# Loads of raw A and B moved from SyncE's queue to ScalarE's

**Trace summary.** How to read it: one execution, slowest core, us unless ns; L and a number is a source line. 1 busy time by engine, 2 the same in 40 slices (tenths; PEclk the granted TensorE clock), 3 DMA queues, 4 the chain that set the end, 5 groups by cost and what they waited for, 6 DMA issues and landing times.

```text
span 787.6 us, 14538 instructions
## 1 busy us (share of the span) xinstructions
PE 733.2 (93%) x4192; PEld 646.6 (82%) x4192; DVE 576.8 (73%) x1151; ACT 171.8 (22%) x343; POOL 167.8 (21%) x114
## 2 busy tenths in 40 slices
PE   1696869999999999999999999999999999999997
PEld 1685758888888888888888888888888888888886
DVE  4959746787777777877777788777777877777762
ACT  2441212221222222212222221122222212222200
POOL 4601112212122222121222211112222121222210
PEclk9898798999999999999999999999999999999999
DMA  9735454566765555667655566665554676655551
GB/s 199 149 96 159 121 152 147 143 181 190 196 191 154 166 162 144 189 193 196 171 165 164 154 161 193 193 193 161 164 162 139 188 194 194 178 164 165 160 170 54
DMA packets 123347, 130.28 MB, mean 165 GB/s; under 512 B 12738, under 2 KB 106947, under 8 KB 123332
## 3 DMA queue, kind: packets, MB, share of 16 engines
q1 hardware_dynamic: 122756, 129.57, 59.1%
q10 hardware_dynamic: 576, 0.52, 0.3%
HBM read 79.70 MB, written 50.33 MB: 165 GB/s over the span
## 4 chain that ended last, share of the span: by engine, by line
SPq 39%; DVE 27%; issue 17%; DMA 8%; PE 6%; DVEq 1%; ACT 1%; POOL 0%; ACTq 0%; POOLq 0%
SPq L227 19%; SPq L244 11%; DVE xl L723 9%; DMA b_raw<-in_L_cond_lora_B_w 7%; SPq L254 5%; DVE s L732 5%; DVE a_turned L751 3%; SPq L264 3%; DVE res L918 2%; DVE res L924 2%; PE edge L568 2%; PE main L568 2%; DMA w_raw<-in_L_cond_base_weight 2%; DVE b_split L773 1%; PE right L568 1%
## 5 line engine op out<-in xcount | busy, mean ns | idle before, releaser
L568 PE MATMUL right<-wh,xh 128*128 128x512 f32 (+1 forms) x528 | 208.9, 396 | 16.6 <-DVE t L810 16.5
L568 PE MATMUL prod<-t,s 128*128 128x512 f32 x720 | 169.1, 390 | 0.7 <-DVE res L911 0.7
L442 POOL TENSOR_TENSOR s<-xl,s 128x1024 fp32r<-128x1024 f32 x30 | 72.3, 2410 | 438.5 <-PE right L568 426.1
L568 PEld LDWEIGHTS prod<-t,s 128*128 128x128 f32 x720 | 135.4, 188 | 29.8 <-DVE res L911 1.1
L568 PE MATMUL edge<-wh,xh 128*128 128x288 f32 x512 | 147.7, 298 | 0.0
L568 PE MATMUL main<-wh,xh 128*128 128x288 f32 x512 | 147.0, 296 | 0.0
L764 DVE STREAM_TRANSPOSE b_turned<-b_raw 128x256 f32<-128x256 f32 x64 | 42.7, 675 | 107.3 <-DMA b_raw<-in_L_cond_lora_B_w 107.3
L568 PEld LDWEIGHTS right<-wh,xh 128*128 128x128 f32 x528 | 101.8, 193 | 17.6 <-DVE t L810 16.7
L568 PEld LDWEIGHTS edge<-wh,xh 128*128 128x128 f32 x512 | 96.3, 192 | 21.4
L433 POOL TENSOR_TENSOR s<-xh 128x1024 fp32r<-128x1024 f32 x30 | 73.0, 2432 | 143.1 <-PE prod L568 97.1
L568 PEld LDWEIGHTS main<-wh,xh 128*128 128x128 f32 x512 | 95.3, 189 | 0.1
(11 more groups left out here) (82 smaller groups left out, 984.5 us busy)
## 6 DMA issues: line engine op xcount, KB each, us to landing
x_raw<-in_x SPq DMA_DIRECT2D x256, 128.0 KB, 3.3
out<-res SPq DMA_DIRECT2D x64, 512.0 KB, 2.8
b_moving<-b_bounce SPq DMA_DIRECT2D x192, 128.0 KB, 3.3
b_bounce<-b_split SPq DMA_DIRECT2D x64, 256.0 KB, 3.0
a_raw<-in_L_cond_lora_A_w SPq DMA_DIRECT2D x128, 64.0 KB
b_raw<-in_L_cond_lora_B_w SPq DMA_DIRECT2D x128, 64.0 KB, 1.8
w_raw<-in_L_cond_base_weight SPq DMA_DIRECT2D x12, 256.0 KB, 10.9
w_raw<-in_L_cond_base_weight ACTq DMA_DIRECT2D x4, 128.0 KB, 4.9
```

Of the source, the lines that this page charges most:

```text
L442: nc.gpsimd.tensor_tensor(s4[:, :, :], xl[:, 0].bitcast(F32), s2[:, :, :].bitcast(F32), ALU.subtract).then_inc(s4_ready, 1)
L568: return nc.tensor.matmul(bank, stationary, moving, start=first, stop=last, skip_group_check=True)
```

**Timings so far.**

- median of 3 runs: 787.03 us (786.24 to 787.96)
- profiled execution: 789.31 us, span 787.6 us
- TensorE matmul busy: 733.2 us, 93%
- VectorE busy: 576.8 us, 73%
- ScalarE busy: 171.8 us, 22%
- GpSimd busy: 167.8 us, 21%
- mean granted TensorE clock: 0.981
- chain that ended last, by engine: SyncE's queue 39%, VectorE 27%, issue 17%, DMA 8%, TensorE 6%

**Computes.**

```python
# x (128, 64, 1024), ids (128,), W (1024, 1024), bias (1024,)
# lora_A (32, 16, 1024), lora_B (32, 1024, 16)
y = einsum('bsd,od->bso', x, W) + bias
h = einsum('bsd,brd->bsr', x, lora_A[ids])
y = y + einsum('bsr,bor->bso', h, lora_B[ids])
out = x + y
```

**Patch.** The loads of raw A and B leave SyncE's list and enter ScalarE's, as one function per tile that reads the two adapter numbers once and uses them for A and for B (before, they were read once for A and again for B). The first batch stands between ScalarE's weight casts 3 and 4. The batches of pairs 1, 2 and 3 stand behind the B casts of the pair before. In the loop the batch of pair p + 2 stands behind the B casts of pair p + 1 and ahead of the copy of h's low part of pair p. What is waited for stays the same.

```diff
@@ block.sync
-            def adapters(p, t): ...
-            def load_a(p, t, first=False): ...
-            def load_b(p, t, first=False): ...
...
-            sp.wait_ge(ids_step, 4)
-            load_a(0, 0, True)
-            load_a(0, 1, True)
-            load_b(0, 0, True)
-            load_b(0, 1, True)
...
-            load_a(1, 0)
...
             def one_pair(p, b, i, one_more, two_more):
...
                 if one_more:
                     write_b(p + 1, 0)
                     write_b(p + 1, 1)
-                if two_more:
-                    load_a(p + 2, 0)
-                    load_a(p + 2, 1)
-                    load_b(p + 2, 0)
-                    load_b(p + 2, 1)
                 store(p, b, 0)
                 store(p, b, 1)
@@ block.scalar
+            def adapters(p, t):
+                return [act.value_load(ids_ok[0:1, bass.ds(2 * SPT * p + SPT * t + s, 1)], min_val=0, max_val=NADAPT - 1)
+                        for s in range(SPT)]
+
+            def load_adapters(p, t, first=False):
+                chosen = adapters(p, t)
+                if not first:
+                    act.wait_ge(a_is_turned, 2 * (p - 1) + t + 1)
+                for s in range(SPT):
+                    act.dma_start(
+                        a_raw[:, t, s, :],
+                        lora_a[bass.ds(chosen[s], 1)].rearrange("a r (v c) -> (a v) r c", c=P),
+                    ).then_inc(a_landed[t], 16)
+                if not first:
+                    act.wait_ge(b_is_turned, 2 * (p - 1) + t + 1)
+                for s in range(SPT):
+                    act.dma_start(
+                        b_raw[:, t, s, :],
+                        lora_b[bass.ds(chosen[s], 1)].rearrange("a (p o) r -> (a p) (o r)", p=P),
+                    ).then_inc(b_landed[t], 16)
...
             for n in range(2, NW):
                 high_w(n)
+                if n == 3:
+                    act.wait_ge(ids_step, 4)
+                    load_adapters(0, 0, True)
+                    load_adapters(0, 1, True)
...
             high_b(0, 0, True)
             high_b(0, 1, True)
+            load_adapters(1, 0)
+            load_adapters(1, 1)
             high_x(1, 1, 0, False)
             high_x(1, 1, 1, False)
             keep_h_low(0, 0)
...
             high_b(1, 1)
+            load_adapters(2, 0)
+            load_adapters(2, 1)
             high_x(2, 0, 0)
...
             high_b(2, 1)
+            load_adapters(3, 0)
+            load_adapters(3, 1)
             def one_pair(p, b, i, one_more, two_more):
...
                     high_b(p + 1, 0)
                     high_b(p + 1, 1)
+                if two_more:
+                    load_adapters(p + 2, 0)
+                    load_adapters(p + 2, 1)
                 keep_h_low(p, 0)
```

More of the change, by code:

```diff
@@ L225, in _ @@
         def _(sp):
-            def adapters(p, t):
-                return [sp.value_load(ids_ok[0:1, bass.ds(2 * SPT * p + SPT * t + s, 1)], min_val=0, max_val=NADAPT - 1)
-                        for s in range(SPT)]
             def load_x(p, t, first=False):
@@ L237, in load_x @@
                     ).then_inc(x_landed[t], 16)
[L239 to L257, removed]
             def write_b(p, t, first=False):
@@ L305, in _ @@
             read_b(0, 1, True)
-            load_a(1, 0)
-            load_a(1, 1)
-            load_b(1, 0)
-            load_b(1, 1)
             load_x(2, 0)
@@ L313, in _ @@
             write_b(1, 1)
[L314 to L317, removed]
             store(0, 0, 0)
@@ L325, in _ @@
             write_b(2, 1)
[L326 to L329, removed]
             store(1, 1, 0)
```

**After the run.** The kernel now needs 0.85% more time.

The change made the kernel slower: 793.96 us (four runs, 793.69 to 794.28) against 787.43 us (four runs, 786.24 to 787.96), a ratio of 1.0085 with a 95% interval of 1.0068 to 1.0103. The profiled executions are nearer to each other, 794.28 against 789.31 us, with spans of 792.5 and 787.6 us.

A forecast was written before the change was run, and what follows sets the result against it. A loop through SyncE and VectorE, a little above TensorE's own work, was taken to set the pair; breaking it wins 14 to 15 us against 11 to 12 lost on ScalarE, giving 784 us, range 774 to 796.

The forecast's parts named there:

- a loop through SyncE and VectorE: Steady pairs: SyncE issues raw B last, VectorE waits 107.3 us for it, and the next B write waits for VectorE.
- Where the 14 came from: Steady pairs: TensorE's waits for VectorE's split of h, 22.7 us; 25 without the longest add up to 14.4, to be regained.
- A part of the longest wait, 8.3 us: TensorE's longest single wait for VectorE's split of h, 8.3 us, of which TensorE can get back a part.
- The steady pair: ScalarE's batch, about 8.8 us, just fits: 5.70 us idle before h's low copy, B transposes some 3 us sooner.
- The rival on record: ScalarE batch of 10 us or more: h copy late in all pairs, start loses more, about 796 us; slower 0.36.
- The start: ScalarE's first batches delay weight casts about 4 us, x casts and first h copy about 5 more, then 2 to 3.

**Why the prediction was wrong.**

The forecast was 784 us, faster, as 14 to 15 us won in the steady pairs less 11 to 12 us lost at the start. The kernel became slower, 793.96 against 787.43 us. The mechanism was right on both sides; the size of the loss at the start was not.

**Main cause: ScalarE issues the first four batches of adapter loads (one batch per pair, eight loads and four reads of adapter numbers) ahead of casts and copies for which VectorE and TensorE wait.** By pair 3, counted from 0, the kernel is 17.3 us behind, and from there to the last pair it wins 13.0 us back. With the first four batches back on SyncE and the loop left on ScalarE the kernel took 779.59 us against 789.17 for the kernel before on that chip, 9.6 less; with the loop put back on SyncE and the first batches on ScalarE it took 801.66, 12.5 more. So the loss comes from the start and the gain from the loop, but for a few microseconds: 3.2 were lost by pair 3 with the loop alone moved, and 4.1 won behind it with the start alone moved, the latter unexplained. With two of the four batches moved behind the casts and copies, still on ScalarE, it took 783.31 us and had 10.5 of the 17.3 us back by pair 3: it is the place in ScalarE's list that costs, not its queue.

**The gain: said to be about 14 us, because a loop through SyncE and VectorE sets the pair; right.** A pair went from 22.68 to 22.22 us, 13.0 us over 28 pairs, and VectorE's waits for raw B from 107.3 us to 4.2. One way to break the loop is shown as well: with all loads left on SyncE, the second read of each adapter number gone and the first reads drawn together ahead of the loads, SyncE's stretch between the B write and the end of the B loads fell from 12.0 to 8.3 us, pairs took the same 22.22 us, and the kernel took 774.06 us, 15.1 less than before. The move to ScalarE was not needed for the gain.

**Where the 14 came from: right by luck.** It was read as TensorE's waits for the split of h over the whole run, 22.7 us in 26 waits, without the longest. Two of these waits are not of the steady pairs. The longest, 8.28 us, is in pair 1, before the products, and it was in every run that did not delay it further. One of 7.49 us is in pair 2. Without both only 6.9 us are left. More came back because the view of waits shows less idle time than there is. Here are two steady pairs of TensorE, of the kernel before and then of the kernel after, with the turn of h as the last line of each:

```profile
415.21 0.29 PE L568 MATMUL main<-wh,xh 128*128 128x288 f32 x1
415.35 0.29 PE L568 MATMUL edge<-wh,xh 128*128 128x288 f32 x1
415.75 0.32 PE L572 MATMUL prod<-ident,h_split 128*96 128x128 f32 x1
```

```profile
426.82 0.29 PE L556 MATMUL main<-wh,xh 128*128 128x288 f32 x1
426.95 0.29 PE L556 MATMUL edge<-wh,xh 128*128 128x288 f32 x1
427.09 0.27 PE L560 MATMUL prod<-ident,h_split 128*96 128x128 f32 x1
```

Before, the turn starts 0.40 us after the matmul ahead of it, and after, 0.14. No wait is listed before the turn at 415.75, since a matmul's modelled length, 0.29 us here, covers most of the gap. Over the 28 pairs the first turn of a pair starts 0.55 us behind the matmul ahead of it before the change and 0.13 after it, which is 11.6 of the 13.0 us.

**A part of the longest wait, 8.3 us, was to come back as well: wrong.** That wait became 11.38 us. With all loads on SyncE and single reads it stayed 8.30.

**The steady pair: said to just fit on ScalarE; right.** A batch was put at 8.8 us; it took 8.6 (415.46 to 424.06), and the h copy behind it waits for TensorE and not for ScalarE.

**The rival on record, a batch of 10 us or more, the h copy late in all pairs, about 796 us: near in time, not in mechanism.** A batch in the loop took 8.6 us and delayed no h copy in the steady pairs; the loss lies at the start.

**The start: said to cost 4 us for the first batch, 5 for the second, and 2 to 3 for the third and fourth together; this is the step that failed.** TensorE's timelines of the kernel before and of the kernel after, at the same instructions:

```profile
36.39 2.05 PE L568 MATMUL edge<-wh,xl 128*128 128x256 f32 x8 [5.82 <-DVE wh L756]
...
45.44 0.27 PE L572 MATMUL prod<-ident,h_split 128*96 128x128 f32 x1
45.46 1.13 PE L568 MATMUL edge<-wl,xh 128*128 128x224 f32 x8
...
53.13 0.40 PE L568 MATMUL main<-b_moving,h_stat 98*128 98x288 f32 x1 [1.02 <-DVE h_stat L791]
...
80.09 0.45 PE L572 MATMUL prod<-ident,h_split 128*96 128x128 f32 x1 [8.28 <-DVE h_split L785]
...
119.56 0.45 PE L572 MATMUL prod<-ident,h_split 128*96 128x128 f32 x1 [7.49 <-DVE h_split L785]
```

```profile
39.88 2.04 PE L556 MATMUL edge<-wh,xl 128*128 128x256 f32 x8 [9.03 <-DVE wh L744]
...
55.02 0.42 PE L560 MATMUL prod<-ident,h_split 128*96 128x128 f32 x1 [5.41 <-DVE h_split L773]
55.09 2.03 PE L556 MATMUL edge<-wl,xh 128*128 128x224 f32 x8
...
64.52 0.41 PE L556 MATMUL main<-b_moving,h_stat 98*128 98x288 f32 x1 [1.01 <-DVE h_stat L779]
...
94.60 0.45 PE L560 MATMUL prod<-ident,h_split 128*96 128x128 f32 x1 [11.38 <-DVE h_split L773]
...
121.27 6.65 PE L556 MATMUL prod<-t,s 128*128 128x512 f32 x16 [9.99 <-ACT res L534]
...
138.18 0.27 PE L560 MATMUL prod<-ident,h_split 128*96 128x128 f32 x1
```

The first batch costs 3.5 us (36.39 to 39.88, where 4 were said). By 64.52 the delay is 11.4, so the second costs 7.9 and not 5. Part of this is TensorE's clock: behind the new wait of 5.41 us eight matmuls take 2.03 us where they took 1.13. The granted clock falls within that wait: it is 1.00 from 50 to 52 us and 0.50 to 0.52 from 52 to 59 us, the lower of TensorE's levels, 1.2 GHz; in the kernel before it is 1.00 from 42 to 58 us. By 94.60 the delay is 14.5, another 3.1 for the third batch. The fourth stands ahead of the copy that frees the first product's buffer, so that TensorE waits 9.99 us in the middle of pair 2; this takes the place of the 7.49 us wait that stood later in that pair, and leaves 17.3 in pair 3, 2.8 more. So third and fourth cost 5.9 us together and not 2 to 3, and the sum is 17.3 and not 11 to 12.

**What the size missed.** The forecast had a batch's length nearly right, 8.8 us, but let only 5 us of the second and 2 to 3 us of the third and fourth reach TensorE, the last figure by an estimate that no row carries. On ScalarE's list a batch at the start is 7.8 to 9.9 us in which no cast and no copy runs: the second one moved the x cast behind it from 40.83 to 51.94 us, where 4 us from the first batch and 5 more had been counted. The Trainium skill (DMA: Bandwidth & Descriptors, Issuing engines are not separate DMA queues) says that issuing from several engines at once saves only the sequencer's time to start a transfer, "which is usually small relative to the DMA itself". For one load the trace agrees in the main: its share of a batch of 8.6 us is about 1.1 us, against a median of 4.0 us from issue to landing for B. But eight loads with four reads stand in ScalarE's list as one piece, and that piece is the cost here.

**What to carry to other kernels.**

ScalarE's list held its issues and its arithmetic in one order here, and a batch was 7.8 to 9.9 us without a cast or a copy. So count a batch of issues as an instruction of its whole length and ask at each place in the list what stands behind it, at the start above all, where nothing runs ahead yet. Before work is moved off a queue that is late, look for work on it that is done twice: here dropping the second reads of the adapter numbers, at 3.7 us a pair, was enough for the whole gain in the pairs, and the move added a cost at the start. And read what a loop costs from the length of a period against the work in it, not from a total of waits, which mixes the start with the steady part and can show less idle time than there is.

**What the runs showed of the hardware that was not expected.**

Raw B landed a median of 4.0 us after its issue from ScalarE's queue in the kernel after (3.8 and 3.9 us in two other runs with the loop's loads there) and 1.8 to 1.9 us from SyncE's. The trace speaks for the traffic and not for the queue. In a steady pair of the kernel after, the first two B loads of a batch, issued at 418.67 us while loads of x were on their way and the view gave the DMA engines as fully busy (1.15), landed in 4.4 and 4.9 us. The third, issued at 423.17 us in a stretch with a share of 0.54, landed in 1.9 us from the same queue. In the kernel before, B was issued at 424.49 us in a stretch with a share of 0.11, and its first load landed in 1.7 us. No run moved the queue alone, so the cause stays open.

The second reads cost SyncE 3.7 us a pair (12.0 against 8.3 us for the same stretch, with the reads that remain drawn together), where 3.2 had been read off the gaps before the B loads.
